# Two 64-row groups of TensorE for the projection of a triangle update, and a gate bias that VectorE keeps in PSUM

## The chip, the cores and the metric

The kernel runs on one core of a Trainium2 chip. The metric is the device time of one execution in microseconds (us), taken as the median over several runs; less is better. The profile is of one further execution.

## The reference

The input x is a 128 x 128 grid of positions with 32 channels each, in float32. Two layers with different weights follow one another. Each adds an update to x:

```
z   = layernorm(groupnorm(x))                 # over the 32 channels of a position; gamma, beta
a   = sigmoid(z @ W_ag + b_ag) * (z @ W_ap + b_ap)
b   = sigmoid(z @ W_bg + b_bg) * (z @ W_bp + b_bp)
g   = sigmoid(z @ W_g + b_g)
tri = einsum('ikc,jkc->ijc', a, b)            # 128 x 128 x 128, for each of the 32 channels
x   = x + g * (layernorm(tri) @ W_z + b_z)
```

The group norm has one group for each channel (mean and variance over all 128 x 128 positions). The five products with z are one projection from 32 to 160 channels: 96 gates and 64 values.

## The kernel before

The grid lies with one of its sides on the 128 partitions; the other side (128 positions) and the channels lie along the free dimension. The work is written out by hand for each engine: five instruction streams that meet at semaphores, in one fixed order, with no scheduler. All of PSUM is one array `ps` of 8 banks with 512 float32 each. A layer goes through these stages:

- **Norm.** VectorE makes the moments of the channels (L662), `gn_affine` the scale and shift; VectorE (L682) and GpSimd (L312) normalise into `y`. TensorE multiplies `y` by a centering matrix (`centre`, L421), which also turns positions onto the partitions: 8 steps of 16 positions. ScalarE squares (L558), VectorE sums (L687) and writes the normalised `zn` (L696).
- **Split.** ScalarE (`high_part`, L567) and GpSimd (`low_part`, L317) write `zn` as a high and a low float16 part into `hl`. A transposing DMA from SyncE's queue turns `hl` into `zt`: 128 rows, which are two positions by (32 high, 32 low) channels, for each pair of positions. Channel 31 of the high part is a constant 1 that carries the bias.
- **Projection.** 32 groups of 4 positions (`project`, L436). For each pair of positions, `zt` is the stationary operand and `w_pair` the moving one: 2 x 160 columns, of which the first 160 are zero in rows 64 to 127 and the last 160 are zero in rows 0 to 63. Two matmuls (high and low part of the weights) add into one bank. A group takes 2 banks and 4 matmuls; four pairs of banks take turns (`PJ_BANKS` = 0, 4, 6, 2), so group g waits for VectorE to be done with group g-4. ScalarE makes the 96 gates of the 4 positions (`gates`, sigmoid, L573) into `sig`; VectorE multiplies the 64 values with 64 of the gates into `ab` (`gated`, L706). GpSimd builds `w_pair` (L306) in `folded`, from `w_hi`, `w_lo` and a 0/1 mask `half`: for layer 0 ahead of the group norm, for layer 1 between the group norm and the low parts of layer 0.
- **Gate bias.** The part g * b_z of the update needs no `tri`, so it is added to the resident x (`xa`) early: `gb = sig * b_out`, `xa += gb`. GpSimd does 6 of the 8 steps (L328, L334) while the projection runs, behind the low parts and ahead of its share of the next stage. VectorE does the last 2 (L715, L720) right behind its last `gated`, through one SBUF buffer `gb_dve`.
- **Triangle.** 8 banks of 4 channels (`einsum`, L448), waiting for the last `ab`. ScalarE copies 6 of the banks out (`tri_copy`, L577) and squares all (L586); VectorE copies banks 2 and 6 (L725) and adds the squares (L732); GpSimd adds up banks 0 to 5 as they were copied (`add_banks`, L346: 5 additions, each waiting for the one before). TensorE adds the channels of banks 6 and 7 (L456) and then GpSimd's sum (L460). Square roots and reciprocals follow.
- **Output.** For each of 8 steps: transpose (`tri_to_channels`, L476), copy (L601), product with `w_out` (`project_out`, L488), gate times reciprocal deviation by GpSimd (`gate_scale`, L353), product (L771) and sum into `xa` (L780) by VectorE; in layer 0 also the way back to channels for the next layer (L405), in layer 1 the output DMAs.

Between stages TensorE multiplies idle data (`keep_busy`, L498).

Of the kernel before, what the change touches and what calls it, by code (L numbers as in the profile page):

```python
# [29 lines left out]
ALU = mybir.AluOpType  # L30
# [5 lines left out]
LAYERS = 2  # L36
# [46 lines left out]
C_HALF = C_MASK + PG  # L83
C_END = C_HALF + 2
# [9 lines left out]
ROWS = [GROUPS * (t % GP) + t // GP for t in range(N)]  # L94

# [26 lines left out]
def build(nc, x, xc, weights, consts, out):  # L122
    ctx = ExitStack()
    with ctx:
# [19 lines left out]
        w_pair = sb("w_pair", [N, LAYERS, 2, 2, PROJ], F16)  # L144
# [17 lines left out]
        gb_dve = sb("gb_dve", [N, P1, C])  # L162
# [24 lines left out]
        half = cst[:, C_HALF:C_HALF + 2]  # L187
# [8 lines left out]
        BUSY_BANK = 1  # L196

# [28 lines left out]
        s_gb_dve, s_xb_dve = sem("s_gb_dve"), sem("s_xb_dve")  # L226
# [50 lines left out]
        def _(pool):  # L277
# [17 lines left out]
            def folded(L):  # L295
# [8 lines left out]
                pool.wait_ge(s_wl, L + 1)  # L304
                for part, w in enumerate((w_hi, w_lo)):
                    nc.gpsimd.tensor_tensor(w_pair[:, L, part], w[:, L, :].unsqueeze(1).to_broadcast([N, 2, PROJ]),  # L306
                                            half.unsqueeze(2).to_broadcast([N, 2, PROJ]), ALU.mult).then_inc(s_w, 1)
# [12 lines left out]
            def gated_bias(L, k):  # L320

                if k == 0:
                    pool.wait_ge(s_w, 4 * (L + 1))
# [61 lines left out]
        def _(pe):  # L385
# [39 lines left out]
            def project(L, g):  # L425
                pe.wait_ge(s_zt[group_ps(g)[-1] // P1], 16 * (L + 1))
                if g >= PJ_BUFS:
                    pe.wait_ge(s_ab, GROUPS * L + g - PJ_BUFS + 1)
                elif pj_bank(g) >= D_BANK:
                    banks = range(pj_bank(g), pj_bank(g) + PAIRS)  # L430
                    last = max(k for k in range(STEPS) if D_BANK + k % D_BUFS in banks)
                    pe.wait_ge(s_zn, STEPS * L + last + 1)
                for i, p in enumerate(group_ps(g)[::2]):
                    for part in range(2):
                        out_pair = ps[:, pj_bank(g) + i, :].rearrange("q (b w) -> q b w", b=2)[:, :, 0:PROJ]
                        mm = nc.tensor.matmul(out_pair, zt[:, p // 2, :], w_pair[:, L, part],  # L436
                                              start=(part == 0), stop=(part == 1))
                mm.then_inc(s_pj, 1)
# [4 lines left out]
            def einsum(L, e):  # L443
                if e == 0:
                    pe.wait_ge(s_ab, GROUPS * (L + 1))
                for i in range(CE):
# [56 lines left out]
            for L in range(LAYERS):  # L503
# [15 lines left out]
                pe.wait_ge(s_w, 4 * (L + 1))  # L519
# [136 lines left out]
        def _(dve):  # L656
# [51 lines left out]
            def gated_bias(L, k):  # L708

                if k == BIAS_POOL:  # L710
                    dve.wait_ge(s_w, 4 * (L + 1))
                n = BIAS_DVE * L + k - BIAS_POOL
                if n >= 1:
                    dve.wait_ge(s_xb_dve, n)
                nc.vector.tensor_tensor(gb_dve[:, :, :], sig[:, step_ps(k), 2 * C:GATES],  # L715
                                        b_out[:, L, :].unsqueeze(1).to_broadcast([N, P1, C]), ALU.mult).then_inc(s_gb_dve, 1)
                dve.wait_ge(s_gb_dve, n + 1)
                if L == 0:
                    dve.wait_ge(s_load_xa[k], 16)
                nc.vector.tensor_tensor(xa_step(k), xa_step(k), gb_dve[:, :, :].rearrange("q (b g) c -> q b (g c)", b=B),  # L720
                                        ALU.add).then_inc(s_xb_dve, 1)
# [65 lines left out]
            for L in range(LAYERS):  # L787
# [12 lines left out]
                for k in range(BIAS_POOL, STEPS):  # L800
                    gated_bias(L, k)
# [13 lines left out]
def constants():  # L815
# [4 lines left out]
    same_group = group[:, None] == group[None, :]  # L820
# [5 lines left out]
    c[:, C_HALF:C_HALF + 2] = (row // (2 * C))[:, None] == np.arange(2)[None, :]  # L826
# [70 lines left out]
```

## Time and profile before

| | us |
|---|---|
| three timed runs: median (lowest to highest) | 140.32 (139.17 to 140.52) |
| the profiled execution, its own time | 139.02 |
| its span, first to last instruction | 137.2 |
| TensorE matmuls, busy | 115.0 |
| VectorE, busy | 107.3 |
| GpSimd, busy | 101.1 |
| TensorE weight loads, busy (beside the matmuls) | 98.5 |
| ScalarE, busy | 89.9 |

PE is TensorE's matmuls, PEld its weight loads, DVE VectorE, ACT ScalarE, POOL GpSimd. A float32 matmul stands as two records, so the 128 float32 matmuls of a stage are 64 source-level ones. Busy times overlap, so that no sum of them is the span; in the timeline a row of several instructions gives the start of the first and the time to the end of the last.

### The profile page before, as it was taken

The page shows a single profiled execution, that of the slowest core. Times are in us where ns is not written, and L with a number is a line of the kernel's source. Part 1 is how long each engine was busy: PE and PEld are TensorE (multiplying, and loading weights), DVE is VectorE, ACT ScalarE, POOL GpSimd, SP SyncE. Part 2 cuts the span into 40 slices and gives each one's busy share as a digit, 9 for nine tenths or more (in the row PEclk, how much of TensorE's full clock was granted, in tenths as well). Part 3 has the DMA queues.
Part 4 walks back from the last instruction along what each step waited for, and adds up shares of the span by engine and source line. Part 5 has one row for each costly group of instructions (what it writes and reads, how often), then busy time and mean ns, then how long its engine had stood idle before and what let it go on. Part 6 is the DMA issues. An engine that isn't in the chain of part 4 may idle for free.

```text
span 137.2 us, 2496 instructions
## 1 busy us (share of the span) xinstructions
PE 115.0 (84%) x860; PEld 98.5 (72%) x860; DVE 107.3 (78%) x211; ACT 89.9 (65%) x182; POOL 101.1 (74%) x107
## 2 busy tenths in 40 slices
PE   0498999569999699799998799748999699799950
PEld 0388998227777599699986699525777499789950
DVE  0686389967777888769889769977777897968992
ACT  4020189998899889255654069999998988644410
POOL 4973999779999659468960396869999939819750
PEclk9999999999999999999999999999999999999998
DMA  4999403769800000000000000796500000001464
GB/s 125 321 309 389 167 0 72 175 155 131 88 0 7 0 0 0 0 5 0 0 0 5 0 0 0 167 214 143 95 0 0 2 5 0 0 0 61 177 225 153
DMA packets 20840, 10.95 MB, mean 80 GB/s; under 512 B 17467, under 2 KB 17723, under 8 KB 20828
## 3 DMA queue, kind: packets, MB, share of 16 engines
q1 hardware_dynamic: 20640, 10.69, 29.9%
q10 hardware_dynamic: 188, 0.11, 0.4%
q8 instruction: 7, 0.11, 0.3%
q14 instruction: 5, 0.04, 0.1%
HBM read 4.50 MB, written 2.10 MB: 48 GB/s over the span
## 4 chain that ended last, share of the span: by engine, by line
PE 40%; DVE 24%; ACT 12%; POOL 11%; issue 6%; DMA 4%; SPq 1%; DVEq 0%; POOLq 0%
PE ps L436 21%; POOL zt L346 10%; PE ps L421 5%; DVE ss L687 5%; PE ps L488 5%; DVE bn L662 5%; DVE ps L771 5%; DVE zn L696 4%; DMA xt<-in_xc 4%; PE ps L476 3%; ACT sig L573 2%; ACT hl L567 2%; PE ps L498 2%; ACT L618 2%; PE ps L448 2%
## 5 line engine op out<-in xcount | busy, mean ns | idle before, releaser
L436 PE MATMUL ps<-w_pair,zt 128*128 128x320 f16 x256 | 36.7, 299 | 6.1 <-DVE zn L696 3.3
L436 PEld LDWEIGHTS ps<-w_pair,zt 128*128 128x128 f16 x256 | 24.2, 97 | 18.3 <-issue 9.4
L706 DVE TENSOR_TENSOR ab<-ps,sig 128x256 f32<-128x256 f32 x64 | 27.0, 426 | 9.1 <-ACT sig L573 3.2
L573 ACT ACTIVATE sig<-ps 128x384 f32<-128x384 f32 x64 | 30.7, 492 | 3.0 <-PE ps L436 0.4
L353 POOL TENSOR_TENSOR zn<-sig,zt 128x512 f32<-128x512 f32 x16 | 16.6, 1050 | 7.9 <-DVE zt L761 6.0
L317 POOL TENSOR_TENSOR hl<-zn,hl 128x496 f16<-128x496 f32 x16 | 18.0, 1134 | 5.0 <-ACT hl L567 4.9
L448 PE MATMUL ps<-ab 128*128 128x128 f32 x128 | 15.6, 280 | 2.1 <-DVE ab L706 2.1
L448 PEld LDWEIGHTS ps<-ab 128*128 128x128 f32 x128 | 15.2, 196 | 2.7 <-DVE ab L706 2.7
L488 PE MATMUL ps<-w_out,zn 128*128 128x128 f32 x128 | 17.0, 277 | 0.1
L421 PE MATMUL ps<-cst,y 128*128 128x128 f32 x128 | 16.3, 292 | 0.6 <-DVE y L682 0.6
L312 POOL TENSOR_SCALAR y<-xt,gn_small 128x512 f32<-128x512 f32 x12 | 9.9, 838 | 9.2 <-DVE gn_small L677 9.2
L421 PEld LDWEIGHTS ps<-cst,y 128*128 128x128 f32 x128 | 15.9, 206 | 0.9 <-DVE y L682 0.8
L334 POOL TENSOR_TENSOR xa<-xa,gb 128x512 f32<-128x512 f32 x12 | 15.3, 1276 | 0.9
L488 PEld LDWEIGHTS ps<-w_out,zn 128*128 128x128 f32 x128 | 15.5, 192 | 0.5 <-ACT zn L601 0.5
L601 ACT ACTIVATE zn<-ps 128x512 f32<-128x512 f32 x16 | 9.5, 595 | 9.3 <-PE ps L476 9.3
L328 POOL TENSOR_TENSOR gb<-sig,b_out 128x512 f32<-128x512 f32 x12 | 15.3, 1276 | 0.0
L558 ACT ACTIVATE sq<-ps 128x512 f32<-128x512 f32 x16 | 9.4, 588 | 7.0 <-PE ps L421 6.6
L662 DVE BATCH_NORM_STATS2 bn<-xt 128x6 f32<-128x512 f32 x16 | 10.6, 688 | 4.2 <-DMA xt<-in_xc 4.1
L687 DVE TENSOR_REDUCE ss<-sq 128x16 f32<-128x512 f32 x16 | 10.4, 649 | 4.0 <-ACT sq L558 3.9
L771 DVE TENSOR_TENSOR ps<-ps,zn 128x512 f32<-128x512 f32 x14 | 9.7, 695 | 1.9 <-POOL zn L353 1.0
L346 POOL TENSOR_TENSOR zt<-zt,y 128x512 f32<-128x512 f32 x8 | 10.2, 1281 | 1.1
L696 DVE TENSOR_TENSOR zn<-ps,ss 128x512 f32<-128x512 f32 x16 | 10.9, 679 | 0.1
(72 smaller groups left out, 174.2 us busy)
## 6 DMA issues: line engine op xcount, KB each, us to landing
xt<-in_xc SPq DMA_DIRECT2D x8, 256.0 KB, 5.2
xa<-in_x SPq DMA_DIRECT2D x8, 256.0 KB, 6.9
out<-xa SPq DMA_DIRECT2D x8, 256.0 KB, 2.0
zt<-hl SPq DMA_TRANSPOSE x16, 2.8
cst<-in_consts SPq DMA_DIRECT2D x1, 128.0 KB, 5.8
raw<-in_weights ACTq DMA_DIRECT2D x1, 100.0 KB
cst<-in_consts SPq DMA_DIRECT2D x1, 64.0 KB, 7.1
cst<-in_consts ACTq DMA_DIRECT2D x1, 3.0 KB, 3.7
```

The source lines that it names most:

```text
L317: nc.gpsimd.tensor_tensor(hl[:, step_ps(k), 1, 0:C - 1], zn[:, step_ps(k), 0:C - 1], hl[:, step_ps(k), 0, 0:C - 1], ALU.subtract).then_inc ...
L346: nc.gpsimd.tensor_tensor(acc[:, 0, :], so_far, tri[:, step_cols(e)], ALU.add).then_inc(s_acc_pool, 1)
L353: nc.gpsimd.tensor_tensor(grs[:, k % GRS_BUFS], sig[:, step_ps(k), 2 * C:GATES], tot[:, 5, step_ps(k)].unsqueeze(2).to_broadcast([N, P1, C ...
L421: mm = nc.tensor.matmul(ps[:, D_BANK + k % D_BUFS, N * i:N * (i + 1)], y[:, at:at + N], center, start=True, stop=True)
L436: mm = nc.tensor.matmul(out_pair, zt[:, p // 2, :], w_pair[:, L, part], start=(part == 0), stop=(part == 1))
L448: mm = nc.tensor.matmul(ps[:, e, N * i:N * (i + 1)], channel(C + c), channel(c), start=True, stop=True)
L488: mm = nc.tensor.matmul(ps[:, D_BANK + k % P_BUFS, N * i:N * (i + 1)], u[:, k % U_BUFS, N * i:N * (i + 1)], w_out[:, L, :], start=True, st ...
L573: nc.scalar.activation(sig[:, p[0]:p[-1] + 1, :], src[:, :, 0:GATES], ACT.Sigmoid).then_inc(s_sig, 1)
L662: nc.vector.bn_stats(bn[:, k, :], xt[:, step_cols(k)]).then_inc(s_bn, 1)
L687: nc.vector.tensor_reduce(ss[:, 0, step_ps(k)], sq[:, k % 2, :].rearrange("q (p c) -> q p c", c=C), AX.X, ALU.add).then_inc(s_ss, 1)
L706: nc.vector.tensor_tensor(ab[:, :, g::GROUPS, :], src, gate, ALU.mult).then_inc(s_ab, 1)
L771: nc.vector.tensor_tensor(product, bank, grs[:, k % GRS_BUFS].rearrange("j p c -> j (p c)"), ALU.mult).then_inc(s_upd, 1)
```

## The change

The projection multiplies the two positions of a pair by two matmuls, each with 64 rows of `zt` (rows 0 to 63, then 64 to 127) as stationary operand and the same 64 rows of `w_hi` or `w_lo` (160 columns) as moving one. The two write two different banks of the group's pair: the first positions of both pairs go to the first bank, the second ones to the second. A group has 8 matmuls of 160 columns in place of 4 of 320. `w_pair` and `half` are gone, and GpSimd's two multiplications for each layer with them.

The gates and values of a group thus leave PSUM in the order 0, 2, 1, 3. So that positions still end in the right order, the centering matrix permutes its four groups of columns in the same way (`TOKEN_ORDER`); its size is unchanged.

VectorE's two steps of gate bias first copy `b_out` to bank 7, write both products into banks 5 and 6 and then add them to `xa` from there: every one of the four instructions has one operand in SBUF and one in PSUM. The copy waits for the `ab` of the last group but one. `einsum` waits for these banks before channel groups 5 and 6.

```diff
+TOKEN_ORDER = (0, 2, 1, 3)
...
+        BIAS_BANK = 7
+        gb_bank = [5, 6]
...
-                pool.wait_ge(s_wl, L + 1)
-                for part, w in enumerate((w_hi, w_lo)):
-                    nc.gpsimd.tensor_tensor(w_pair[:, L, part], w[:, L, :].unsqueeze(1).to_broadcast([N, 2, PROJ]),
-                                            half.unsqueeze(2).to_broadcast([N, 2, PROJ]), ALU.mult).then_inc(s_w, 1)
...
                 for i, p in enumerate(group_ps(g)[::2]):
-                    for part in range(2):
-                        out_pair = ps[:, pj_bank(g) + i, :].rearrange("q (b w) -> q b w", b=2)[:, :, 0:PROJ]
-                        mm = nc.tensor.matmul(out_pair, zt[:, p // 2, :], w_pair[:, L, part],
-                                              start=(part == 0), stop=(part == 1))
+                    for part, w in enumerate((w_hi, w_lo)):
+                        for b in range(2):
+                            rows = slice(2 * C * b, 2 * C * (b + 1))
+                            mm = nc.tensor.matmul(ps[:, pj_bank(g) + b, PJ_STEP * i:PJ_STEP * i + PROJ],
+                                                  zt[rows, p // 2, :], w[rows, L, :],
+                                                  start=(part == 0), stop=(part == 1))
                 mm.then_inc(s_pj, 1)
...
             def einsum(L, e):
                 if e == 0:
                     pe.wait_ge(s_ab, GROUPS * (L + 1))
+                if e in gb_bank:
+                    pe.wait_ge(s_xb_dve, BIAS_DVE * L + gb_bank.index(e) + 1)
...
-                pe.wait_ge(s_w, 4 * (L + 1))
+                pe.wait_ge(s_w, 2 * (L + 1))
+                pe.wait_ge(s_wl, L + 1)
...
-                nc.vector.tensor_tensor(gb_dve[:, :, :], sig[:, step_ps(k), 2 * C:GATES],
-                                        b_out[:, L, :].unsqueeze(1).to_broadcast([N, P1, C]), ALU.mult).then_inc(s_gb_dve, 1)
...
+            def gated_bias(L):
+
+                dve.wait_ge(s_w, 2 * (L + 1))
+                dve.wait_ge(s_ab, GROUPS * (L + 1) - 1)
+                nc.vector.tensor_copy(ps[:, BIAS_BANK, 0:C], b_out[:, L, :]).then_inc(s_b_ps, 1)
+                dve.wait_ge(s_b_ps, L + 1)
+                for i in range(BIAS_DVE):
+                    nc.vector.tensor_tensor(ps[:, gb_bank[i], :].rearrange("q (p c) -> q p c", c=C),
+                                            sig[:, step_ps(BIAS_POOL + i), 2 * C:GATES],
+                                            ps[:, BIAS_BANK, 0:C].unsqueeze(1).to_broadcast([N, P1, C]),
+                                            ALU.mult).then_inc(s_gb_dve, 1)
+                for i in range(BIAS_DVE):
+                    k = BIAS_POOL + i
+                    dve.wait_ge(s_gb_dve, BIAS_DVE * L + i + 1)
+                    if L == 0:
+                        dve.wait_ge(s_load_xa[k], 16)
+                    nc.vector.tensor_tensor(xa_step(k), xa_step(k), ps[:, gb_bank[i], :].rearrange("q (b w) -> q b w", b=B),
+                                            ALU.add).then_inc(s_xb_dve, 1)
...
-    same_group = group[:, None] == group[None, :]
+    same_group = group[:, None] == np.array(TOKEN_ORDER)[group][None, :]
```

TensorE, start of layer 0's projection (`zt` are the transposed positions, `idle` the filling work), before and then after:

```order
L498 MATMUL ps<-idle 128x128 x6
L436 MATMUL ps<-w_pair,zt 128x2x160 [waits s_zt0,s_w]
L436 MATMUL ps<-w_pair,zt 128x2x160 x3
L436 MATMUL ps<-w_pair,zt 128x2x160 [waits s_zn,s_zt0]
L436 MATMUL ps<-w_pair,zt 128x2x160 x3
```

```order
L499 MATMUL ps<-idle 128x128 x6
L434 MATMUL ps<-w_hi,zt 128x160 [waits s_zt0,s_wl,s_w]
L434 MATMUL ps<-w_hi,zt 128x160
L434 MATMUL ps<-w_lo,zt 128x160 x2
L434 MATMUL ps<-w_hi,zt 128x160 x2
L434 MATMUL ps<-w_lo,zt 128x160 x2
L434 MATMUL ps<-w_hi,zt 128x160 [waits s_zn,s_zt0]
```

Each group of four wide matmuls has become eight narrow ones, two and two on alternating halves of the rows; the place of the waits, one for each group, is the same.

VectorE, end of layer 0's projection (`ab` are the gated values, `xa` the resident x, `y` holds the triangle's banks, `zt` its sums), before and then after:

```order
L706 TENSOR_TENSOR ab<-ps,sig 128x128x2 [waits s_sig] x32
L715 TENSOR_TENSOR gb_dve<-sig,b_out 128x512 [waits s_w]
L720 TENSOR_TENSOR xa<-xa,gb_dve 128x512 [waits s_load_xa6,s_gb_dve]
L715 TENSOR_TENSOR gb_dve<-sig,b_out 128x512 [waits s_xb_dve]
L720 TENSOR_TENSOR xa<-xa,gb_dve 128x512 [waits s_load_xa7,s_gb_dve]
L725 COPY y<-ps 128x512 [waits s_tri]
```

```order
L708 TENSOR_TENSOR ab<-ps,sig 128x128x2 [waits s_sig] x32
L714 COPY ps<-b_out 128x32 [waits s_ab,s_w]
L717 TENSOR_TENSOR ps<-sig,ps 128x512 [waits s_b_ps]
L717 TENSOR_TENSOR ps<-sig,ps 128x512
L726 TENSOR_TENSOR xa<-xa,ps 128x512 [waits s_load_xa6,s_gb_dve]
L726 TENSOR_TENSOR xa<-xa,ps 128x512 [waits s_load_xa7,s_gb_dve]
L731 COPY y<-ps 128x512 [waits s_tri]
```

One small copy is added, both products come ahead of both sums, and the tiles of the products are in `ps`. On TensorE the einsum behind it has two new waits:

```order
L449 MATMUL ps<-ab 128x128 [waits s_ab]
L449 MATMUL ps<-ab 128x128 x19
L449 MATMUL ps<-ab 128x128 [waits s_xb_dve]
L449 MATMUL ps<-ab 128x128 x3
L449 MATMUL ps<-ab 128x128 [waits s_xb_dve]
L449 MATMUL ps<-ab 128x128 x7
```

Of the 32 matmuls, the 21st and the 25th (the first of banks 5 and 6) now wait for VectorE's sums into `xa`.

## Rows read from the trace of the kernel before

**Rows 1.** The page, chain that ended last: shares of the span by line.

```profile
PE ps L436 21%; POOL zt L346 10%; PE ps L421 5%; DVE ss L687 5%; PE ps L488 5%; DVE bn L662 5%; DVE ps L771 5%; DVE zn L696 4%; DMA xt<-in_xc 4%; PE ps L476 3%; ACT sig L573 2%; ACT hl L567 2%; PE ps L498 2%; ACT L618 2%; PE ps L448 2%
```

**Rows 2.** Chain in order of time, layer 0: start us, us, what.

```profile
30.34 0.44 DVE ab L706
...
30.91 14.30 PE ps L436 x104
45.24 0.50 ACT sig L573
...
45.76 0.43 DVE ab L706
...
46.24 1.23 PE ps L448 x8
...
48.72 0.49 ACT y L577
...
56.70 1.16 PE ps L460 x8
```

**Rows 3.** Timeline of GpSimd, layer 0, then layer 1; idle before in brackets.

```profile
28.24 3.31 POOL L317 TENSOR_TENSOR hl<-zn,hl 128x496 f16<-128x496 f32 x3 [1.29 <-ACT hl L567]
31.51 1.27 POOL L328 TENSOR_TENSOR gb<-sig,b_out 128x512 f32<-128x512 f32 x1
...
45.80 1.28 POOL L334 TENSOR_TENSOR xa<-xa,gb 128x512 f32<-128x512 f32 x1
49.28 1.66 POOL L346 TENSOR_TENSOR zt<-y 128x512 f32<-128x512 f32 x1 [2.21 <-ACT y L577]
51.09 5.56 POOL L346 TENSOR_TENSOR zt<-zt,y 128x512 f32<-128x512 f32 x4
...
109.08 1.28 POOL L334 TENSOR_TENSOR xa<-xa,gb 128x512 f32<-128x512 f32 x1
112.56 1.67 POOL L346 TENSOR_TENSOR zt<-y 128x512 f32<-128x512 f32 x1 [2.21 <-ACT y L577]
```

**Rows 4.** Timeline of VectorE behind the last gated values, layer 0.

```profile
46.10 1.52 DVE L715 TENSOR_TENSOR gb_dve<-sig,b_out 128x512 f32<-128x512 f32 x1
...
48.39 0.69 DVE L715 TENSOR_TENSOR gb_dve<-sig,b_out 128x512 f32<-128x512 f32 x1
49.11 0.69 DVE L720 TENSOR_TENSOR xa<-xa,gb_dve 128x512 f32<-128x512 f32 x1
```

**Rows 5.** Timeline of TensorE's weight loads, then matmuls: one group of four.

```profile
26.50 0.40 PEld L436 LDWEIGHTS ps<-w_pair,zt 128*128 128x128 f16 x4 [0.82 <-issue]
26.53 0.70 PE L436 MATMUL ps<-w_pair,zt 128*128 128x320 f16 x4 [0.51 <-DVE zn L696]
```

**Rows 6.** Chain, layer 0: a stream of float32 matmuls.

```profile
60.59 0.89 PE ps L488 x8
```

**Rows 7.** Timeline of ScalarE, then of VectorE, four instructions back to back each.

```profile
29.82 1.63 ACT L573 ACTIVATE sig<-ps 128x384 f32<-128x384 f32 x4
30.34 1.57 DVE L706 TENSOR_TENSOR ab<-ps,sig 128x256 f32<-128x256 f32 x4 [0.46 <-ACT sig L573]
```

**Rows 8.** Groups by line and shape: busy us, mean ns of one, idle before.

```profile
L771 DVE TENSOR_TENSOR ps<-ps,zn 128x512 f32<-128x512 f32 x14 | 9.7, 695 | 1.9 <-POOL zn L353 1.0 <-PE ps L488 0.8
L692 DVE RECIPROCAL ss<-ss 128x16 f32<-128x16 f32 x16 | 3.9, 242 | 0.0
```

**Rows 9.** Timeline of TensorE: einsum, its sums for banks 6 and 7, and the last matmuls.

```profile
46.24 7.81 PE L448 MATMUL ps<-ab 128*128 128x128 f32 x64 [1.04 <-DVE ab L706]
53.89 2.04 PE L456 MATMUL ps<-ab 128*128 128x128 f32 x16
...
130.37 2.01 PE L488 MATMUL ps<-w_out,zn 128*128 128x128 f32 x16
```

**Rows 10.** Stretches: busy of PE, PEld, DVE, ACT, POOL; granted clock; DMA share, GB/s.

```profile
134.00:136.00 2.00, 0.00 (x0) 0.00 (x0) 0.78 (x2) 0.00 (x0) 0.00 (x0) 1.00 0.51 192
136.00:137.20 1.20, 0.00 (x0) 0.00 (x0) 0.00 (x0) 0.00 (x0) 0.00 (x0) 0.50 0.32 118
```

More of the change, by code:

```diff
@@ L82 @@
 C_MASK = 3 * N
-C_HALF = C_MASK + PG
-C_END = C_HALF + 2
+C_END = C_MASK + PG
 F_FOLD, F_CENTER, F_ONES = range(3)
@@ L143, in build @@
         w_lo = sb("w_lo", [N, LAYERS, PROJ], F16)
-        w_pair = sb("w_pair", [N, LAYERS, 2, 2, PROJ], F16)
         w_out = sb("w_out", [N, LAYERS, N])
@@ L161, in build @@
         gb = sb("gb", [N, 2, P1, C])
-        gb_dve = sb("gb_dve", [N, P1, C])
         tri = y[:, :]
@@ L186, in build @@
         mask = cst[:, C_MASK:C_MASK + PG]
-        half = cst[:, C_HALF:C_HALF + 2]
         ps = ctx.enter_context(nc.psum_tensor("ps", [N, 8, BANK], F32))
@@ L225, in build @@
         s_gb, s_xb = sem("s_gb"), sem("s_xb")
-        s_gb_dve, s_xb_dve = sem("s_gb_dve"), sem("s_xb_dve")
+        s_b_ps, s_gb_dve, s_xb_dve = sem("s_b_ps"), sem("s_gb_dve"), sem("s_xb_dve")
         s_tri, s_tri_copy, s_tri_copy_dve, s_tri_sq = sem("s_tri"), sem("s_tri_copy"), sem("s_tri_copy_dve"), sem("s_tri_sq")
@@ L322, in gated_bias @@
                 if k == 0:
-                    pool.wait_ge(s_w, 4 * (L + 1))
+                    pool.wait_ge(s_w, 2 * (L + 1))
                 pool.wait_ge(s_sig, GROUPS * L + last_group(k) + 1)
@@ L706, in gated @@
                 nc.vector.tensor_tensor(ab[:, :, g::GROUPS, :], src, gate, ALU.mult).then_inc(s_ab, 1)
[L708 to L714, printed above, removed]
-                nc.vector.tensor_tensor(gb_dve[:, :, :], sig[:, step_ps(k), 2 * C:GATES],
-                                        b_out[:, L, :].unsqueeze(1).to_broadcast([N, P1, C]), ALU.mult).then_inc(s_gb_dve, 1)
[L717 to L721, printed above, removed]
+            def gated_bias(L):
[15 more added lines that the diff above has]
+                                            ALU.add).then_inc(s_xb_dve, 1)
             def tri_copy(L, e):
@@ L799, in _ @@
                     gated(L, g)
-                for k in range(BIAS_POOL, STEPS):
-                    gated_bias(L, k)
+                gated_bias(L)
                 tri_sums(L)
@@ L825, in constants @@
     c[:, C_MASK:C_MASK + PG] = (row % PG)[:, None] == np.arange(PG)[None, :]
-    c[:, C_HALF:C_HALF + 2] = (row // (2 * C))[:, None] == np.arange(2)[None, :]
     return c
```

## The prediction

> **What bounds the kernel now.** I read first the chain that ended last, by line: TensorE's projection L436 holds 21% of it, GpSimd's additions L346 hold 10% [rows 1]. Then the same chain in order of time [rows 2]. In layer 0 the projection starts as a hand-over between engines (one TensorE group, one sigmoid, one product); from 30.91 it is one unbroken piece of 104 matmuls in 14.30 us, that is 137.5 ns each and 0.55 us for each of 26 groups (groups 6 to 31). Nothing else ends last there. Behind it come the last sigmoid, the last `ab` (it ends at 46.19), the first einsum bank, ScalarE's copies (the second ends at 49.21), and five additions on GpSimd from 49.28 to 56.70.
>
> How far are the next engines behind? Back to back, four sigmoids take 1.63 us and four products 1.57 us [rows 7]. Less one instruction's own length (0.50 and 0.43 [rows 2]) and divided by three, that is 0.38 us for a group on either. So a faster TensorE gains at most 0.17 us for a group before ScalarE sets the pace.
>
> Then GpSimd's timeline [rows 3]. From 28.24 it works without a pause: three low parts, then from 31.51 to 47.08 the twelve bias instructions. It then idles 2.21 us for ScalarE's copy. That idle time is the only slack of the engine that carries the next piece of the chain. Whatever the projection gains beyond 2.2 us in a layer, GpSimd will still be in its bias instructions.
>
> **Part 1: the projection.** No row shows a 64-row matmul, or a 160-column one in float16, so the cost of a group, p, is bounded from the nearest rows. Half of 137.5 ns is 69 ns for 160 columns. If the two matmuls of a pair run at the same time in their two halves of the rows, p is 4 x 69 ns = 0.28 us. If they run one after the other with the loads hidden, as they are now, p is 8 x 69 ns = 0.55 us, no change. If each also pays for its weight load, that adds the 0.03 us by which the first load starts ahead of the first matmul [rows 5]: 8 x 99 ns = 0.79 us. The slowest pace of any long stream is that of the float32 matmuls, 0.89 us for 8 records, 111 ns each with a load beside each [rows 6]: 8 x 111 ns = 0.89 us. So p lies between 0.28 and 0.89. Instruction issue does not look like a bound: a load, a matmul and the next load start within some 0.03 us (four loads span 0.40 us, and their starts beside four matmuls of 0.70 us show the second load at the first matmul's start [rows 5]). I take p near 0.3, since the eight matmuls address two halves and two banks, alternating, and nothing orders a pair's second matmul behind its first.
>
> The Trainium skill, "TensorE: Matmul & The Clock Gate", section "Part 3: Packing small matmuls — row/col tiling", says the same of matmuls in different row groups: they run at once, some 4 ns apart in their starts. No row here shows that. By it p would be about 0.29 us.
>
> With p near 0.3 the pace is set elsewhere. ScalarE and VectorE need 0.38. The ring of four bank pairs needs, for four groups: 0.13 us from the end of `ab` to the next TensorE group (30.78 to 30.91 [rows 2]), about 0.45 us for that group until its last result has landed, 0.50 for the sigmoid, 0.43 for `ab`, two hand-overs of 0.02; together 1.55 us, 0.39 for a group. I take 0.40. The groups up to 5 are paced by ScalarE's other work and do not move. The sigmoid of group 6 starts near 31.4, 25 steps of 0.40 make 41.4, and with sigmoid and product the last `ab` ends near 42.4 in place of 46.19: 3.8 us earlier.
>
> **What is late next.** ScalarE's second copy would be ready 3.8 us earlier too, at 45.4. GpSimd finishes its bias at 45.80 + 1.28 = 47.08, unmoved, because its start depends on the low parts and not on TensorE, and its last step needs the gates of group 23 only. So the first addition starts at 47.08 in place of 49.28: 2.20 us. In layer 1 it is 112.56 less 110.36, again 2.20 us [rows 3]. The other 1.6 us become idle time of the other engines. The full gain therefore holds for any pace up to 0.55 - 2.20/26 = 0.465 us for a group.
>
> **Part 2: the bias through PSUM.** VectorE's first bias product took 1.52 us, the same instruction later 0.69 [rows 4]; during the first, GpSimd was in its last bias sum (45.80 to 47.08 [rows 3]). Both engines then had two inputs in SBUF each. The other way round, GpSimd's first addition took 1.66 and gave way to the next after 1.81 us, while the later ones follow at (5.56 - 1.28)/3 = 1.43 us [rows 3]; VectorE was in `xa<-xa,gb_dve` (49.11 to 49.80) at its start. After the change VectorE has one SBUF input in each of these, like L771, whose 14 took 695 ns each beside a busy GpSimd [rows 8]. So the first addition loses its extra 1.81 - 1.43 = 0.38 us, in each layer, on the chain. Ends for this term: 0 (something else delayed it) and 0.38.
>
> VectorE itself is off the chain here. Its part was 3.7 us (46.10 to 49.80 [rows 4]); now it is a copy of 32 columns, below the 242 ns of L692 and at least about 0.1, plus four instructions between 0.60 and 0.70: 2.7 to 3.1 us. From 42.4 it ends near 45.3. Behind it waits the copy of bank 2, needed by GpSimd's second addition at 48.5. The new waits of einsum at banks 5 and 6 come five banks after its start: 64 records take 7.81 us [rows 9], so bank 5 starts 4.9 us after the last `ab`, while VectorE's first sum into `xa` is done after about 2.2 us, its second after 2.9. No wait; if the copy and products cost twice as much, still none.
>
> **Part 3: what leaves GpSimd.** Two `w_pair` products in each layer, ahead of or within stages where GpSimd later waits (1.29 us ahead of 28.24 [rows 3]). Nothing on the chain: 0. The centering matrix only has other contents: 0. TensorE's new wait on `w_lo` is met long before.
>
> **Sum.** For each layer 2.20 + 0.38 = 2.58 us, for two 5.16 us. The profiled execution took 139.02 us, so 133.9. The median of the runs shown is 140.32, 0.9% above it; I scale by that: 135.1 us, 3.7% faster.
>
> **Rivals.**
>
> 1. *The pairs don't run together, the loads stay hidden* (p about 0.55). For it: the engine still streams the same 1280 columns, and nothing in this trace shows two matmuls at once. Against it: what is said above on halves and banks. Only the 0.38 of part 2 is left: 139.02 - 0.76 = 138.3, on the median's scale 139.5, no change. A partial gain (a pace between 0.47 and 0.55) lies between this and the forecast.
>
> 2. *The pairs run one after the other and pay for their loads*: the slower side. Price: (0.79 - 0.55) x 26 = 6.2 us in each layer at the last `ab`, all on the chain, less 0.38. That is 11.7 us: 150.7, or 152.1 on the median's scale. For it: a load now hides behind 137.5 ns of streaming, later it would have 69. Against it: loads start 0.10 to 0.14 apart with no sign that they fill that time [rows 5]. It decides from the point at which 26 groups lose 0.7 + 0.38 us, p above 0.59 us, or 74 ns for a matmul; that is only 5 ns over the 69.
> The Trainium skill, same page, section "Back-to-back issue gap", speaks for it: pairs of load and matmul of 128 columns sustained about 81 ns against 56 for the matmul alone. Carried to 160 columns this estimate gives some 94 ns, p = 0.75 us and a time near 150. That section's figure is not for different row groups, and this case's 137.5 ns for 320 columns shows no such surcharge.
>
> 3. *TensorE's clock falls.* Its wait ahead of L460 grows from 0.77 us (55.93 to 56.70 [rows 2, 9]) to about 2.0 us. Once the last matmul had ended at 132.38 [rows 9], the granted clock was still 1.00 up to 136 and 0.50 after it, 1.2 GHz in place of 2.4 [rows 10]. So an idle stretch of 3.6 us had kept it; 2.0 should. If it fell, the matmuls of the output stage alone (0.89 us for 8 records, 64 of them in a layer) would cost 7 us more in each: about 148.
>
> **How the numbers follow.** Forecast 0.72, with its own range 133.3 to 136.8 (a run-to-run spread of 1% as shown, part 2 between 0 and 0.38, first groups). A partial gain 0.05, rival 1 0.11, rival 2 0.09, rival 3 0.03. A measurement of this kernel can tell about 1% from no change. Faster by over 1%: 0.72 and most of the partial gain, 0.76. Within 1%: 0.12. Slower: 0.12. The range takes in the partial gain and the upper end of rival 1's neighbourhood: 133.2 to 139.4; rivals 2 and 3 are left out.
>
> **What would show it.** Right: the projection's groups paced at 0.38 to 0.42 us and no longer TensorE's on the chain; GpSimd's first addition directly behind its last bias sum, without idle time, and of 1.28 us like the others; VectorE's first bias product near 0.69 us; the granted clock at 1.00. On the chain GpSimd's bias and low parts should replace much of L436. Wrong: TensorE still unbroken on the chain at 0.55 us or more for a group (rivals 1, 2); weight loads that begin only when a matmul ends; an einsum that stops at bank 5; a first addition of 1.66 us as before.

## The result and the profile after

Over all runs beside the kernel before, the changed kernel takes 133.57 us median (132.9 to 134.27, 4 runs), the kernel before 139.75 (138.7 to 140.52). The ratio is 0.960, 95% interval 0.955 to 0.964. The prediction was 135.1 us, a ratio of 0.963. A second set of runs on another chip gave 134.04 and 139.09 us, ratio 0.964 (0.960 to 0.968). Medians are over all executions, while ratios and their intervals leave out the slow ones, those more than 1.5% above the fastest of the same kernel; so a ratio is not always that of the two medians.

The profiled execution took 134.27 us with a span of 132.5, so 4.75 us less than the profiled one of before. The page's clock row (tenths of full speed in 40 slices):

```profile
PEclk9999999965899999999999999985599999999995
```

Its chain, shares of the span by engine and by line:

```profile
DVE 29%; PE 27%; POOL 14%; ACT 13%; issue 9%; DMA 5%; SPq 2%; DVEq 0%; POOLq 0%
POOL zt L343 8%; DVE ab L708 7%; PE ps L418 5%; DVE ss L689 5%; PE ps L489 5%; DVE ps L777 5%; PE ps L434 5%; DMA xt<-in_xc 5%; DVE zn L698 4%; ACT sig L575 4%; POOL gb L325 4%; PE ps L477 3%; PE ps L449 3%; DVE bn L664 3%; ACT hl L569 2%
```

Against [rows 1] the projection (now L434) has fallen from 21% of the chain to 5%, and GpSimd's bias (L325) is on it, in layer 0 only. In layer 1 this chain runs through VectorE's `ab`, the einsum and ScalarE's copies to GpSimd's third addition, because a copy ends 0.02 us before that addition starts. It is not the copy that this addition needs, which had ended at 109.05, and GpSimd works without idle time there too (rows below); in c_after the chain of layer 1 goes through GpSimd's bias. The clock row has two dips that the kernel before did not have, one in each projection. TensorE's timeline shows the matmuls at both levels of the clock (start, time to the end of the last, x2 are the two of a pair):

```profile
25.14 0.24 PE L434 MATMUL ps<-w_hi,zt 64*128 64x160 f16 x2 [0.89 <-DMA zt<-hl]
25.21 0.25 PE L434 MATMUL ps<-w_lo,zt 64*128 64x160 f16 x2
25.28 0.25 PE L434 MATMUL ps<-w_hi,zt 64*128 64x160 f16 x2
...
32.10 0.37 PE L434 MATMUL ps<-w_hi,zt 64*128 64x160 f16 x2
32.23 0.37 PE L434 MATMUL ps<-w_lo,zt 64*128 64x160 f16 x2
```

Two matmuls start together, the next two 0.07 us later: four pairs, 0.27 us for a group at the full clock. From 28.7 us on the pairs come 0.13 us apart, 0.53 us for a group. The stretches (us, TensorE busy, granted clock, DMA):

```profile
27.00:28.00 1.00, 0.42 (x8) 0.66 0.03 5
28.00:29.00 1.00, 0.27 (x6) 0.50 0.88 193
...
33.00:34.00 1.00, 1.00 (x20) 0.50 1.57 68
34.00:35.00 1.00, 0.99 (x26) 0.93 0.98 215
35.00:38.00 3.00, 2.92 (x64) 1.00 0.28 64
```

So the clock fell to its lower level, 1.2 GHz, after 27 us and came back at 34; groups 3 to 10 ran at it. Before the fall TensorE had idled 1.10 us and then 1.31 us with one short group between them.

GpSimd's timeline answers to [rows 3]:

```profile
28.67 3.32 POOL L314 TENSOR_TENSOR hl<-zn,hl 128x496 f16<-128x496 f32 x3 [1.28 <-ACT hl L569]
...
46.28 1.28 POOL L331 TENSOR_TENSOR xa<-xa,gb 128x512 f32<-128x512 f32 x1
47.52 1.27 POOL L343 TENSOR_TENSOR zt<-y 128x512 f32<-128x512 f32 x1
48.94 5.55 POOL L343 TENSOR_TENSOR zt<-zt,y 128x512 f32<-128x512 f32 x4
...
106.94 1.29 POOL L331 TENSOR_TENSOR xa<-xa,gb 128x512 f32<-128x512 f32 x1
108.19 1.29 POOL L343 TENSOR_TENSOR zt<-y 128x512 f32<-128x512 f32 x1
```

ScalarE's second copy, which that addition also waits for, had ended at 46.51:

```profile
45.92 0.59 ACT L579 ACTIVATE y<-ps 128x512 f32<-128x512 f32 x1
```

The 2.21 us of idle time ahead of the first addition are gone in both layers, and that addition takes 1.27 and 1.29 us in place of 1.66 and 1.67. VectorE's timeline answers to [rows 4]:

```profile
32.62 10.87 DVE L708 TENSOR_TENSOR ab<-ps,sig 128x256 f32<-128x256 f32 x26 [0.28 <-ACT sig L575]
43.41 0.18 DVE L714 COPY ps<-b_out 128x32 f32<-128x32 f32 x1
43.63 1.29 DVE L717 TENSOR_TENSOR ps<-sig,ps 128x512 f32<-128x512 f32 x2
44.83 1.28 DVE L726 TENSOR_TENSOR xa<-xa,ps 128x512 f32<-128x512 f32 x2
```

The last `ab` ends at 43.49 and VectorE's bias at 46.11, 2.7 us in place of 3.7, all of it while GpSimd works on its own bias. TensorE reaches GpSimd's sum early and waits 1.31 us, 0.77 before:

```profile
43.55 7.81 PE L449 MATMUL ps<-ab 128*128 128x128 f32 x64 [1.04 <-DVE ab L708]
51.19 2.04 PE L457 MATMUL ps<-ab 128*128 128x128 f32 x16
54.55 1.16 PE L461 MATMUL ps<-zt,cst 128*128 128x128 f32 x8 [1.31 <-POOL zt L343]
```

The einsum is unbroken (64 records in 7.81 us, as in [rows 9]), so its new waits cost nothing.

**Where the time went, in four pieces.** GpSimd's timeline cuts an execution at points that each kernel has. The first cut is the start of the last three low parts. S0 is the time up to it. A0 and A1 go from there to the end of the fifth addition, in layer 0 and 1; B from the end of A0 to the same cut in layer 1; E from the end of A1 to the end of VectorE's last sum. With the rows above, A0 after is 48.94 + 5.55 - 28.67 = 25.82.

| kernel, profiled execution | S0 | A0 | B | A1 | E |
|---|---|---|---|---|---|
| before | 28.24 | 28.41 | 34.87 | 28.40 | 14.89 |
| after | 28.67 | 25.82 | 34.87 | 25.80 | 14.91 |
| after, second set (c_after) | 27.78 | 25.80 | 34.87 | 25.85 | 14.89 |
| e1, bias through SBUF | 27.85 | 27.35 | 36.10 | 27.48 | 16.79 |
| e2, old projection, bias through PSUM | 28.84 | 28.00 | 34.87 | 28.00 | 14.89 |
| e3, other order of matmuls | 28.68 | 25.77 | 34.88 | 25.80 | 14.89 |
| e4, three bias steps on VectorE | 28.50 | 24.60 | 34.87 | 25.06 | 14.89 |
| e5, repeated matmuls | 28.61 | 25.83 | 36.12 | 25.81 | 16.17 |
| e6, e4 and e5 | 29.05 | 24.34 | 34.86 | 24.09 | 14.90 |
| e7, e1 with filler | 28.16 | 27.36 | 34.86 | 28.13 | 14.90 |
| e9, e5 with filler | 28.80 | 25.80 | 34.87 | 25.83 | 14.89 |
| e10, e6 again | 26.98 | 24.20 | 34.86 | 24.12 | 14.89 |

The change takes 2.59 us out of A0 and 2.60 out of A1 and nothing anywhere else. S0 holds the loading of the inputs and moves by 2 us between these profiled executions, with no order by kernel. The two of the changed kernel differ by 0.9 us in S0 and by 0.9 us in time, which is why single times here say less than the pieces.

### The profile page after: what moved, and what is told of

Its sections match the earlier page's. It is cut to its first block, busy times and chain, and to the rows that moved or that the text cites. A ratio compares the mean times of both kernels' runs of the same rounds, so it can differ in the third digit from the quotient of the medians.

```text
span 132.5 us, 3007 instructions
## 1 busy us (share of the span) xinstructions
PE 107.4 (81%) x1116; PEld 96.3 (73%) x1116; DVE 104.6 (79%) x213; ACT 85.9 (65%) x182; POOL 97.6 (74%) x103
## 4 chain that ended last, share of the span: by engine, by line
DVE 29%; PE 27%; POOL 14%; ACT 13%; issue 9%; DMA 5%; SPq 2%; DVEq 0%; POOLq 0%
POOL zt L343 8%; DVE ab L708 7%; PE ps L418 5%; DVE ss L689 5%; PE ps L489 5%; DVE ps L777 5%; PE ps L434 5%; DMA xt<-in_xc 5%; DVE zn L698 4%; ACT sig L575 4%; POOL gb L325 4%; PE ps L477 3%; PE ps L449 3%; DVE bn L664 3%; ACT hl L569 2%
## 5 line engine op out<-in xcount | busy, mean ns | idle before, releaser
L434 PE MATMUL ps<-w_hi,zt 64*128 64x160 f16 x256 | 27.1, 258 | 7.7 <-DVE zn L698 4.9
L708 DVE TENSOR_TENSOR ab<-ps,sig 128x256 f32<-128x256 f32 x64 | 25.7, 425 | 4.3 <-ACT sig L575 3.2
L434 PE MATMUL ps<-w_lo,zt 64*128 64x160 f16 x256 | 27.4, 258 | 0.0
L575 ACT ACTIVATE sig<-ps 128x384 f32<-128x384 f32 x64 | 26.8, 491 | 0.8 <-PE ps L434 0.4
L434 PEld LDWEIGHTS ps<-w_hi,zt 64*128 64x128 f16 x256 | 15.7, 106 | 14.8 <-issue 11.6
L434 PEld LDWEIGHTS ps<-w_lo,zt 64*128 64x128 f16 x256 | 16.1, 107 | 0.0
L325 POOL TENSOR_TENSOR gb<-sig,b_out 128x512 f32<-128x512 f32 x12 | 15.3, 1279 | 0.0
L738 DVE TENSOR_TENSOR zt<-zt,ps 128x512 f32<-128x512 f32 x14 | 9.6, 685 | 2.4 <-ACT ps L588 1.6
```

The lines of the kernel that those rows point to most:

```text
L325: nc.gpsimd.tensor_tensor(gb[:, k % 2], sig[:, step_ps(k), 2 * C:GATES], b_out[:, L, :].unsqueeze(1).to_broadcast([N, P1, C]), ALU.mult).t ...
L434: mm = nc.tensor.matmul(ps[:, pj_bank(g) + b, PJ_STEP * i:PJ_STEP * i + PROJ], zt[rows, p // 2, :], w[rows, L, :], start=(part == 0), stop ...
L575: nc.scalar.activation(sig[:, p[0]:p[-1] + 1, :], src[:, :, 0:GATES], ACT.Sigmoid).then_inc(s_sig, 1)
L708: nc.vector.tensor_tensor(ab[:, :, g::GROUPS, :], src, gate, ALU.mult).then_inc(s_ab, 1)
```

## The experiments

Times are medians beside the kernel before on the same chip.

### c_after: the changed kernel once more

No edit.

> The changed kernel once more, beside the next two on the same chip, as their measure: 133.5 us, 0.96 of the kernel before. TensorE's clock falls to 0.50 once in each projection and nowhere else; if an execution takes over 134 us, a second fall behind the wait for GpSimd's sum is the theory's reason.

134.04 us (133.4 to 134.44). The clock was at 1.00 outside the two projections, with a wait of 1.60 us for GpSimd's sum in layer 0. The pieces of the profiled execution are those of the first set. The reason that was expected for a time over 134 us, a second fall of the clock, is not borne out: one of 134.05 us had a mean clock of 0.961, and the profiled one, 133.4 us without a second fall, 0.96.

### e2: only the bias

The projection of before, and VectorE's new `gated_bias` (with `einsum`'s waits).

```diff
-                nc.vector.tensor_tensor(gb_dve[:, :, :], sig[:, step_ps(k), 2 * C:GATES],
+                    nc.vector.tensor_tensor(ps[:, gb_bank[i], :].rearrange("q (p c) -> q p c", c=C),
+                                            sig[:, step_ps(BIAS_POOL + i), 2 * C:GATES],
```

> The projection as before with the gate bias of VectorE through PSUM. Theory: TensorE keeps the pace at 0.55 us a group and the last product ends as before; only the first addition on GpSimd falls from 1.66 to 1.28 us, so 0.76 us less than the kernel before (0.5%), and VectorE's first bias product falls from 1.52 to 0.69 us. If the two parts of the change were independent, this one would carry more, up to the 3 us that the rival theory of the projection leaves.

138.52 us beside 138.94, ratio 0.995 (0.992 to 0.999). GpSimd's timeline in layer 0:

```profile
49.88 1.28 POOL L347 TENSOR_TENSOR zt<-y 128x512 f32<-128x512 f32 x1 [2.23 <-ACT y L580]
```

The idle time is as before, the addition itself 0.38 us shorter; A0 and A1 lose 0.41 and 0.40 us. This is the term of the sum, 0.38, by itself.

### e1: only the projection

The changed kernel with the old route of VectorE's bias through `gb_dve`, without the waits at banks 5 and 6.

```diff
-                    nc.vector.tensor_tensor(ps[:, gb_bank[i], :].rearrange("q (p c) -> q p c", c=C),
-                                            sig[:, step_ps(BIAS_POOL + i), 2 * C:GATES],
+                nc.vector.tensor_tensor(gb_dve[:, :, :], sig[:, step_ps(k), 2 * C:GATES],
```

> The changed projection with VectorE's gate bias as before (products through the SBUF buffer gb_dve, both inputs of each instruction in SBUF). Theory: GpSimd's bias and additions carry the end of the stage, and VectorE's four instructions now fall into GpSimd's bias work instead of behind it; each pair that meets costs GpSimd the 0.38 us or more that its first addition lost before. Then GpSimd's six bias steps end about 1.5 us later in each layer, the kernel takes 136.5 to 137.5 us (2.5 to 3.5% over the changed kernel), and VectorE's products show well over 0.69 us. Rival, the prediction's own term: only the first addition is slowed, 0.38 us a layer, 134.3 us. Second rival: the route through PSUM is worth nothing, same time as the changed kernel.

139.15 us beside 138.94, ratio 0.997 (0.992 to 1.003). The faster projection alone gives nothing that can be measured. The loss against the changed kernel is 5 us and more, beyond the theory's 3 to 4, so the theory had only part of it. VectorE's and GpSimd's timelines in layer 0:

```profile
42.44 0.86 DVE L716 TENSOR_TENSOR gb_dve<-sig,b_out 128x512 f32<-128x512 f32 x1
43.33 1.66 DVE L721 TENSOR_TENSOR xa<-xa,gb_dve 128x512 f32<-128x512 f32 x1
45.03 1.66 DVE L716 TENSOR_TENSOR gb_dve<-sig,b_out 128x512 f32<-128x512 f32 x1
46.72 1.66 DVE L721 TENSOR_TENSOR xa<-xa,gb_dve 128x512 f32<-128x512 f32 x1
```

```profile
42.83 1.61 POOL L332 TENSOR_TENSOR xa<-xa,gb 128x512 f32<-128x512 f32 x1
44.41 1.73 POOL L326 TENSOR_TENSOR gb<-sig,b_out 128x512 f32<-128x512 f32 x1
46.22 1.62 POOL L332 TENSOR_TENSOR xa<-xa,gb 128x512 f32<-128x512 f32 x1
47.79 1.73 POOL L344 TENSOR_TENSOR zt<-y 128x512 f32<-128x512 f32 x1
```

In the kernel before VectorE's bias fell into GpSimd's idle time and the two met twice in a layer. Now every instruction of one meets one of the other: three of VectorE's take 1.66 us in place of 0.69 and the first 0.86, four of GpSimd's 1.61 to 1.73 in place of 1.28. A0 is 1.53 us longer than in the changed kernel, A1 1.68. The other half of the loss is in B and E, where nothing was edited. TensorE's timeline in layer 0 and the stretches (TensorE busy, granted clock), the last of them in layer 1:

```profile
55.25 1.16 PE L460 MATMUL ps<-zt,cst 128*128 128x128 f32 x8 [2.98 <-POOL zt L344]
56.24 1.65 PE L476 MATMUL ps<-cst,y 128*128 128x128 f32 x8
57.69 1.98 PE L488 MATMUL ps<-w_out,zn 128*128 128x128 f32 x8
```

```profile
56.00:57.00 1.00, 1.00 (x9) 0.83 0.00 0
57.00:58.00 1.00, 1.00 (x6) 0.50 0.06 16
...
118.00:119.00 1.00, 0.17 (x1) 0.55 0.00 0
```

TensorE had waited 2.98 us for GpSimd's late sum, and inside the work behind it, from 57 us on, the clock was at 0.50 until about 60. Eight records of L488 took 1.98 us in place of 1.06 or 1.16. In layer 1, behind a wait of 2.79 us, it had fallen before the work began at 118.83. B is 1.23 us longer and E 1.88. That is rival 3 of the prediction, at a smaller price. The profiled execution took 139.85 us with a mean clock of 0.926; the five shortest of the ten, 137.17 to 138.89 us, had 0.935 to 0.950, so the clock's part differs between executions.

### e7: e1 with TensorE kept busy

```diff
+                for c in range(C - 8, C):
+                    nc.tensor.matmul(ps[:, PLAIN_BANK, 0:N], channel(C + c), channel(c), start=True, stop=True)
                 for e in PLAIN_PE:
```

> The changed projection with VectorE's bias through SBUF (139.2 us when run) and eight more matmuls, whose result is not used, ahead of the sums of banks 6 and 7, so that TensorE idles about 1.2 us in place of 3.0 ahead of GpSimd's sum. Theory: of the 5.6 us that the route through SBUF costs, 3.1 are the meetings with GpSimd's bias and additions, and the rest is TensorE's clock, which fell to 0.50 behind that idle stretch; with the filler the clock stays at 1.00 and the kernel takes 136 to 137 us. Rival: the clock is no cause, 139 us or more.

137.34 us beside 138.82, ratio 0.990 (0.985 to 0.994). TensorE now waits 1.17 us:

```profile
55.58 1.16 PE L462 MATMUL ps<-zt,cst 128*128 128x128 f32 x8 [1.17 <-POOL zt L344]
57.87 1.16 PE L490 MATMUL ps<-w_out,zn 128*128 128x128 f32 x8
```

B and E are back at 34.86 and 14.90 us: between the profiled executions, more work on TensorE gave 3.1 us back in those two pieces. Between the medians it is 1.8 us, and the mean clocks of e1's executions say that the clock did not cost the same in all of them. A0 stays at 27.36; A1 is 28.13, as VectorE's delayed copy of bank 2 held up GpSimd's second addition there for 1.23 us. So in the profiled executions the route through SBUF costs 3 to 4 us by the meetings (A0 and A1, e1 and e7) and up to 3 us by the clock.

### e8: both matmuls of a pair on the same 64 rows

```diff
-                            rows = slice(2 * C * b, 2 * C * (b + 1))
+                            rows = slice(0, 2 * C)
```

> The changed kernel with both matmuls of each pair reading rows 0 to 63 (the second positions are left out and the first ones taken twice, so the values differ; the count and size of all instructions are the same). Theory: what makes the projection fast is that the two halves of the rows work at once; on one half the eight matmuls of a group follow one another at 67 ns or more, 0.55 us a group at the full clock, and the time goes back to that of the old projection with the new bias, 138.5 us. Rival 2 of the prediction: they also pay for their loads, 0.75 us or more a group, 148 us or more. Other rival: smaller matmuls are enough, a group stays near 0.3 us, 133.5 us.

The kernel leaves out the second positions of each pair and computes the first ones twice. It took 170.55 us, ratio 1.23. None of the three numbers. TensorE's timeline at the start of the projection and later, then the stretches (busy of TensorE, its loads, VectorE, ScalarE, GpSimd; granted clock):

```profile
26.36 0.29 PE L434 MATMUL ps<-w_hi,zt 64*128 64x160 f16 x2 [1.31 <-DMA zt<-hl]
26.50 0.30 PE L434 MATMUL ps<-w_lo,zt 64*128 64x160 f16 x2
...
32.15 0.47 PE L434 MATMUL ps<-w_hi,zt 64*128 64x160 f16 x2
32.41 0.47 PE L434 MATMUL ps<-w_lo,zt 64*128 64x160 f16 x2
```

```profile
30.00:60.00 30.00, 30.00 (x227) 30.00 (x226) 12.52 (x30) 15.03 (x32) 17.91 (x15) 0.50 0.23 37
60.00:70.00 10.00, 8.96 (x62) 8.64 (x61) 6.09 (x11) 7.15 (x14) 3.65 (x3) 0.74 0.00 0
```

At the full clock two matmuls take 0.14 us, so each 0.07: on one half of the rows they follow one another, 0.55 us for a group, and the loads stay hidden. What makes the projection fast is the two halves at once, and rival 2's price for loads does not exist. But the clock fell to 0.50 as in the changed kernel and never came back in 30 us of unbroken matmuls, so that a group took 1.07 us. It came back in the einsum behind them, where it was 0.72 from 64 to 66 us and 1.00 from 66 on. In the changed kernel, with both halves in use, it came back within the projection: at 34 us, behind matmuls without a gap from 31.35 on.

### e3: the two halves one behind the other in program order

```diff
-                    for part, w in enumerate((w_hi, w_lo)):
-                        for b in range(2):
-                            rows = slice(2 * C * b, 2 * C * (b + 1))
...
+                for b in range(2):
+                    rows = slice(2 * C * b, 2 * C * (b + 1))
+                    for i, p in enumerate(group_ps(g)[::2]):
+                        for part, w in enumerate((w_hi, w_lo)):
```

> The changed kernel with the eight matmuls of a group in another order: all four of rows 0 to 63, then all four of rows 64 to 127. Theory: matmuls start in program order and two run at once only where neighbours use different row groups, so of eight only the two border ones overlap: a group takes about 6 x 67 ns = 0.40 us at the full clock in place of 0.27, and twice that while the clock is at half. The last product then comes later by up to 1 us a layer, within the slack to GpSimd's bias: 133.6 to 136 us. Rival: the halves run as independent queues, the order does not matter, and a group stays at 0.27 us.

133.23 us, ratio 0.959 (0.953 to 0.965), that of the changed kernel. The theory fell. TensorE's timeline, where the records of one operand's name still come in twos:

```profile
36.19 0.26 PE L434 MATMUL ps<-w_hi,zt 64*128 64x160 f16 x2
36.26 0.26 PE L434 MATMUL ps<-w_lo,zt 64*128 64x160 f16 x2
36.32 0.26 PE L434 MATMUL ps<-w_hi,zt 64*128 64x160 f16 x2
36.39 0.26 PE L434 MATMUL ps<-w_lo,zt 64*128 64x160 f16 x2
```

In program order a `w_hi` is never followed by a `w_hi`, yet two of them start together: the first matmul of rows 64 to 127, fifth in the group, starts with the first of rows 0 to 63. A group still takes 0.27 us. The halves work off their own matmuls side by side.

### e4: a third bias step on VectorE

```diff
-BIAS_DVE = 2
+BIAS_DVE = 3
...
-        gb_bank = [5, 6]
+        gb_bank = [4, 5, 6]
```

(GpSimd's `residual` waits for VectorE's sum where the step is VectorE's.)

> One bias step of each layer moved from GpSimd to VectorE (three on VectorE, products in banks 4, 5, 6; einsum waits at bank 4 too). Theory: GpSimd's bias carries the end of the stage; 2.6 us less of it in each layer shifts its first addition until ScalarE's second copy sets it, which came 1.05 us (layer 0) and 0.84 us (layer 1) ahead of GpSimd in the changed kernel. So 1.5 to 1.9 us less, 131.8 us, and GpSimd idles about 1.5 us ahead of its first addition. Rival: VectorE's longer part (1.2 us more) delays its copy of bank 2 or the einsum at bank 4 and takes the gain back: no change or slower.

132.39 us, ratio 0.953 (0.947 to 0.959). A0 and A1 lose 1.22 and 0.74 us, 2.0 in all. GpSimd's timeline:

```profile
46.12 1.28 POOL L343 TENSOR_TENSOR zt<-y 128x512 f32<-128x512 f32 x1 [1.34 <-ACT y L582]
```

It idles again, 1.34 us, for ScalarE's copy: GpSimd's bias had been what set the first addition in the changed kernel, and with 2.6 us less of it the next limit is 1.2 and 0.7 us away.

### e5 and e6: the first groups' matmuls repeated

```diff
+RAMP = (3, 3, 2, 2, 2)
...
-                for i, p in enumerate(group_ps(g)[::2]):
+                for i, p in [ip for _ in range(RAMP[g] if g < len(RAMP) else 1) for ip in enumerate(group_ps(g)[::2])]:
```

> The changed kernel with the matmuls of the first five groups of each layer issued again (3, 3, 2, 2, 2 times in all, same results), so that TensorE is busier where its granted clock fell to 0.50 (28 to 34 us in layer 0). Theory: the clock then stays at 1.00 through the projection, the last product comes some 0.6 us earlier in each layer, and the time stays that of the changed kernel (within 0.5 us), because GpSimd's bias still sets the first addition. Rival: the fallen clock is on the path, 1 us or more is gained.

> Three bias steps on VectorE together with the repeated matmuls of the first groups. Theory: with GpSimd out of the way ScalarE's second copy sets the first addition, so what the clock gives back now counts: 0.4 to 0.6 us in each layer less than with three bias steps alone, about 131.3 us, and GpSimd's idle time ahead of its first addition shrinks from 1.34 to about 0.8 us. Rival: the clock stays low anyway or VectorE's chain binds, no difference to three bias steps alone (132.4 us).

e5 took 134.69 us (134.09 to 137.97), ratio 0.971 (0.959 to 0.982), not less than the changed kernel. Its stretches:

```profile
27.00:31.00 4.00, 2.55 (x56) 1.83 (x54) 2.63 (x6) 3.99 (x10) 2.71 (x4) 1.00 0.74 164
...
56.00:58.00 2.00, 2.00 (x11) 1.76 (x10) 0.52 (x2) 1.05 (x3) 0.00 (x0) 0.50 0.00 0
```

The repeats held the clock at 1.00 through both projections, and A0 and A1 did not move by it. But the einsum came earlier, and TensorE's wait for GpSimd's sum grew:

```profile
54.49 1.84 PE L462 MATMUL ps<-zt,cst 128*128 128x128 f32 x8 [2.02 <-POOL zt L344]
```

Behind 2.02 us (2.12 in layer 1) the clock fell where it had not behind 1.31; B is 1.25 us longer than in c_after, E 1.28. This is an execution of 136.85 us with a mean clock of 0.969, and one of 137.97 us had 0.969 as well. The other three took 134.09, 134.39 and 134.69 us with 0.998, 0.982 and 0.984, near the changed kernel's 133.4 to 134.44 (c_after). So the clock does not fall behind that wait in every execution; how long TensorE waited in the shorter ones is not on record. In e6, where GpSimd's sum comes earlier too, that wait is 0.40 us and the clock stays up until the end of the kernel: 131.74 us, ratio 0.952 (0.944 to 0.960). Against e4 A0 and A1 lose another 0.26 and 0.97 us; the medians (132.39 and 131.74) and their intervals don't separate the two.

### e9: e5 with filler

The repeats of e5 and, as in e7, five unused matmuls ahead of the sums of banks 6 and 7.

> The repeated matmuls of the first groups, and five unused matmuls (about 1.1 us) ahead of the sums of banks 6 and 7. With the repeats alone (134.7 us) the clock fell to 0.50 behind a wait of 2.0 us of TensorE for GpSimd's sum. Theory: with that wait under 1 us the clock stays at 1.00 all through, and the time is that of the changed kernel or a little less, 133.0 to 133.6 us, since GpSimd's bias still sets the first addition. Rival: the repeats themselves cost the time, 134.5 us or more.

134.33 us, ratio 0.964 (0.961 to 0.968), and c_after beside it 134.04 and 0.964. That lies between the theory's 133.0 to 133.6 and the rival's 134.5. The wait is 0.76 and 0.87 us, and B and E are at 34.87 and 14.89 again. So the loss in e5's profiled execution was the clock behind the wait and not the repeats, and the fall inside the projection costs the changed kernel nothing: with it (c_after) and without it (e9) A0 is 25.80 us. All six executions lay between 133.4 and 134.61 us, where e5 had two near 137 and 138.

### e10: three bias steps and the repeats, five rounds

> Three bias steps on VectorE and the repeated matmuls once more (131.7 us in three rounds). Theory: 131.3 to 132 us, 1.1 to 1.6% under the changed kernel on the same chip, with the clock at 1.00 and GpSimd idle about 1 us ahead of its first addition.

130.93 us (129.34 to 131.42), ratio 0.939 (0.934 to 0.944). That is below both kernels: 3.1 us under the changed one on the same chip, more than expected. A0 and A1 are 1.60 and 1.73 us shorter than in c_after, which accounts for it. e6 has the same two pieces within 0.14 us, so the 0.8 us between its median and this one is not in them; the runs of e6 had no changed kernel beside them on their chip. The small S0 of e10 in the table is that of its shortest execution, 129.34 us. GpSimd idles 0.93 us ahead of its first addition:

```profile
44.20 1.29 POOL L344 TENSOR_TENSOR zt<-y 128x512 f32<-128x512 f32 x1 [0.93 <-ACT y L583]
```

## Why the prediction came out as it did

The forecast and its sum held: 2.58 us a layer were predicted, 2.59 and 2.60 measured. The sum needs no exact pace of the projection, only one below 0.465 us a group on average, and that is why several misses below left it alone. Point by point:

- **The pairs run at once, p near 0.3.** Right, 0.27 us at the full clock (rows of the changed kernel), and e8 shows that the two halves of the rows are the reason: on one half it is 0.55. The Trainium skill, "TensorE: Matmul & The Clock Gate", section "Part 3: Packing small matmuls — row/col tiling", says that such matmuls run at once; here they do. The same section says that matmuls start and end strictly in program order. In e3 they do not, across the halves: the fifth of a group starts with the first. The measurement decides.
- **The reason given for p.** Wrong, without effect on the sum. The alternation in program order, which the prediction gave as its reason for p, does not matter (e3).
- **The last `ab` at 42.4.** Off by 0.66 us: it came at 43.49 with the stage starting 0.43 us later. The step that failed is the ring at 0.40 us a group from group 6 on. While the clock was at 0.50 TensorE needed 0.53 us for a group and set the pace; afterwards it was ScalarE's 0.38. It cost nothing, since the slack to GpSimd was predicted as 1.6 us and 1.05 of it were left (ScalarE's second copy ended at 46.51, GpSimd's bias at 47.56).
- **GpSimd's bias is late next, 2.20 us.** Right. In both layers the addition follows directly. e4 confirms the bound, and by what distance the next one follows. The sign that GpSimd's low parts would be on the chain did not show: of its work ahead of the addition the page lists L325 alone, with 4%.
- **The bias through PSUM, 0.38 us.** Right as a term beside the old projection (e2: 0.41). Wrong as a statement of what the edit is worth in the change. The prediction looked at the meetings in the trace of before, two in a layer, and did not ask how many there would be once VectorE's bias ran beside GpSimd's. e1 says: all of them. Without this edit the change is worth nothing (0.997), and 1% where TensorE is kept busy as well (e7).
- **Clock at 1.00.** Wrong in the projection: it fell in both. The prediction looked for a fall only behind the einsum, and took for safe what TensorE had idled at the end of the kernel, 3.6 us at 1.00. Behind 2.02 us in one execution of e5 it did fall, so the 2.0 us predicted for the changed kernel would not have been safe. The real wait was 1.31 us (1.60 in c_after). It was shorter because the slow clock in the projection had made the einsum later: without that fall, in e5, it is 2.02. That the forecast still held there is luck, two misses that cancelled.
- **Rival 3's price, 7 us in each layer.** Too high for the waits that occurred. It took the clock as down through the whole output stage. In e5 and e1 it came back after some 3 to 7 us, and B or E grew by 1.2 to 1.9 us.
- **Rival 1's price, 139.5 us.** The mechanism at the full clock was sized well (0.55 us a group in e8), but with the clock as it was in e8 a group took 1.07 us, and the time was 170.55. The upper end of the range left that out.
- **Rival 2.** No surcharge for loads: 0.07 us a matmul in e8 with a load beside each. The estimate of 94 ns, worked out from the Trainium skill, "TensorE: Matmul & The Clock Gate", section "Back-to-back issue gap", does not carry over; this case's trace has 69. The upper bound of p rests on a misreading: 111 ns is not the slowest pace of a long stream, as the einsum's 64 records take 7.81 us, 122 ns each [rows 9]. Nothing else hangs on it.
- **Nothing on the chain from the removed `w_pair` products, the einsum's waits, the copy.** Right; B and E are unchanged to 0.02 us, and the einsum is unbroken.

Left open: why the clock fell in the projection and not before with idle stretches of the same kind, and why it stayed down in e8. The changed kernel differs from the one before in two things at once: its matmuls have 64 rows, and TensorE is busy for less time in the first groups. e5 shows that repeating the same matmuls prevents the fall in the projection. No run varied the rows alone at equal busy time, so whether they matter is not shown. Open too is why e5's clock fell behind the wait in some executions only.

## What to carry to other kernels

When a stage gets faster, ask which engine's work behind or beside it now overlaps what it used to follow, and look there for operands in the same memory: the second edit here, worth 0.5% alone, is what let the first one count. Then follow the wait that grows: an engine that arrives early idles longer, and TensorE can pay for that with its clock in a stage that nobody touched. To compare kernels whose start is noisy, cut the profiled executions at points that all of them have, and compare the pieces.

## What the runs showed of the hardware

- Matmuls on rows 0 to 63 and 64 to 127 with outputs in different banks run at once, each half in its own order: 8 of 160 columns in 0.27 us at the full clock, and the same when the second half's four stand behind the first half's in the program (e3).
- With the matmuls on one half only, TensorE's granted clock was 0.50 through 30 us of unbroken work in layer 0 and 29 in layer 1 (e8).
- In the profiled executions the clock was at 1.00 behind waits of up to 1.60 us for GpSimd's sum (changed kernel, c_after, e7), and fell to 0.50 around waits of 2.02, 2.12, 2.79 and 2.98 us (e5, e1). The fall came inside the work that followed in layer 0 of e1 (work from 55.25, 0.83 in the microsecond from 56) and before its start in layer 1 (0.55 in the microsecond from 118, work from 118.83). Executions of e5 with a mean clock of 0.998 show that it does not always come.
- VectorE and GpSimd, each with two SBUF inputs, both slow down when they meet: 0.69 to 1.66 us and 1.28 to 1.73 us (e1). With one of VectorE's inputs in PSUM neither does (0.70 or less and 1.28 us, changed kernel).
